# Expert gate and up products: two half products of 64 rows issued side by side, and new step lists

### Which function is being tuned?

```python
g = jnp.einsum('bsh,ehi->ebsi', x, routed_gate)   # h = 192, i = 384
u = jnp.einsum('bsh,ehi->ebsi', x, routed_up)
h = jax.nn.silu(g) * u
out_e = jnp.einsum('ebsi,eih->ebsh', h, routed_down)
```

### Which lines change?

For an even tile the last matmul of gate and the last of up, and for an odd tile the first of each, now take 64 rows: gate those of rows 0 to 63, up those of rows 64 to 127, one right behind the other. An even tile ends with its two half products, an odd tile begins with its own. `fb_gate` and `fb_up` become one tile `fb_twice` that has the input in both halves, and their zero fills go. The three lists are rewritten.

```diff
-            for upper_rows in (..., cs[STATE:128, :], fb_gate[KB:128, :]):
+            for upper_rows in (..., cs[STATE:128, :]):
                 gp.memset(upper_rows, 0.0).then_inc(s_const, 1)
-            gp.memset(fb_up[0:KB, :], 0.0).then_inc(s_const, 1)
...
-                A(fb_up[KB:128, c], mix("t2b", g)[0:KB, c], ACT.Copy)
-                A(fb_gate[0:KB, c], mix("t2b", g)[0:KB, c], ACT.Copy)
+                for rows in (slice(0, KB), slice(KB, 128)):
+                    A(fb_twice[rows, c], mix("t2b", g)[0:KB, c], ACT.Copy)
...
-                for w, (hi_rows, full_sem) in enumerate(((fb_gate, gate_full.sem), (fb_up, up_full.sem))):
-                    M(out[w], gua_hi[w][:, cols], fa_hi[:, c], start=True, stop=False, skip_group_check=True)
+                rows = slice(0, KB), slice(KB, 128)
+                full_sems = gate_full.sem, up_full.sem
+                opens = t % 2 == 1
+                if opens:
+                    for w in range(2):
+                        M(out[w], gub_lo[rows[w], cols], fb_twice[rows[w], c], start=True, stop=False, skip_group_check=True)
+                for w in range(2):
+                    M(out[w], gua_hi[w][:, cols], fa_hi[:, c], start=not opens, stop=False, skip_group_check=True)
                     M(out[w], gua_lo[w][:, cols], fa_hi[:, c], start=False, stop=False, skip_group_check=True)
                     M(out[w], gua_hi[w][:, cols], fa_lo[:, c], start=False, stop=False, skip_group_check=True)
-                    M(out[w], gub_hi[w][:, cols], fb_hl[:, c], start=False, stop=False, skip_group_check=True)
-                    M(out[w], gub_lo[:, cols], hi_rows[:, c], start=False, stop=True, skip_group_check=True).then_inc(full_sem, 1)
+                    ins = M(out[w], gub_hi[w][:, cols], fb_hl[:, c], start=False, stop=opens, skip_group_check=True)
+                    if opens:
+                        ins.then_inc(full_sems[w], 1)
+                if not opens:
+                    for w in range(2):
+                        M(out[w], gub_lo[rows[w], cols], fb_twice[rows[w], c], start=False, stop=True,
+                          skip_group_check=True).then_inc(full_sems[w], 1)
```

More of the change, by code:

```diff
@@ L89 @@
 ORDER = """
[L90 to L94, removed]
+    embed0 xt1 comb0 comb1 embed1 cb0 comb2 norm1 comb3 cb1 f0 h0 f1 xn1 g0 g1 h1 comb4 w0 f2 h2 cb2 xt2 w1 f3 h3 w2
[3 more added lines that the diff above has]
+    t2b cpart store d30 z0 base conv3 route keep d31
 """.split()
@@ L126 @@
 PROLOGUE = """
[L127 to L141, removed]
+    piece0@0 wproj@0 piece1@0 piece2@0 piece3@0 embed0@0 embed1@0 norm1@0 bias@0 piece4@0 xn1@0 piece5@0 piece6@0
@@ new lines @@
+    ta@0 wout@0 tb@0 split@1 piece7@0 dt@0 ga@0 soft0@0 gb@0 x0@0 z0@0 piece8@0 x1@0 x2@0 z2@0 soft1@0 soft2@0
+    soft3@0 conv0@0 soft4@0 soft5@0 soft6@0 bc@0 soft7@0 conv1@0 base@0 soft8@0 conv2@0 z1@0 soft9@0 piece9@0
+    piece10@0 soft10@0 soft11@0 split@2 conv3@0 embed0@1 embed1@1 cum@0 cpart@0 cb0@0 norm1@1 cb1@0 xt2@0 g0@0 g1@0
+    xt1@0 xn1@1 w0@0 xt3@0 xt0@0 cb2@0 ta@1 w1@0 w2@0 tb@1 y0@0 cb3@0 dt@1 cb4@0 w3@0 soft0@1 cb5@0 soft1@1 w4@0
+    soft2@1 soft3@1 s0@0 w5@0 x0@1 y1@0 soft4@1 y2@0 z1@1 soft5@1 s1@0 s2@0 x1@1 soft6@1 x2@1 conv0@1 oa@0 ob@0
@@ new lines @@
+    soft7@1 conv1@1 soft8@1 ga@1 z2@1 gate@0 z0@1 bc@1 soft9@1 conv2@1 soft10@1 soft11@1 glow@0 ss@0 keep@0 cum@1
+    ow0@0 base@1 ow1@0 cpart@1 conv3@1 norm2@0 embed0@2 xt3@1 xn2@0 embed1@2 xt1@1 g1@1 g0@1 gb@1 norm1@2 t2a@0
+    t2b@0 xt2@1 xt0@1 w0@1 cb0@1 f0@0 h0@0 w1@1 cb1@1 f1@0 cb2@1 xn1@2 w2@1 h1@0 route@0 f2@0 y0@1 h2@0 comb0@0 f3@0
+    ta@2 tb@2 comb1@0 h3@0 cb3@1 comb2@0 w3@1 f4@0 s0@1 x0@2 dt@2 h4@0 soft0@2 y1@1 cb4@1 comb3@0 d00@0 cb5@1
+    soft1@2 f5@0 s1@1 x1@2 w4@1 w5@1 x2@2 comb4@0 soft2@2 conv0@2 d01@0 soft3@2 y2@1 h5@0 soft4@2 s2@1 f6@0 comb5@0
@@ L142 @@
+    comb6@0 comb7@0 soft5@2 soft6@2 soft7@2 h6@0 f7@0 z1@2 oa@1 conv1@2 ob@1 h7@0 gate@1 soft8@2 f8@0 f9@0 soft9@2
+    glow@1 store@0 comb8@0 h8@0 comb9@0 soft10@2 ss@1 d10@0 h9@0 ow0@1 ow1@1 d11@0 soft11@2 split@3 bc@2 norm2@1
+    d20@0 f10@0 gb@2 xn2@1 f11@0 z2@2 h10@0 conv2@2 f12@0 h11@0 cum@2 ga@2 d21@0 t2a@1 t2b@1 cpart@2 base@2 d30@0
+    z0@2 conv3@2 route@1 d31@0 keep@1
 """.split()
 EPILOGUE = """
-    xt2@7 xt3@7 xt0@7 f0@6 h0@6 cb0@7 g1@7 f1@6 g0@7 h1@6 store@6 w0@7 w1@7 cb1@7 comb0@6 comb1@6 f2@6 h2@6 comb2@6
@@ L145 @@
[L145 to L149, removed]
@@ L150 @@
-    f9@7 h8@7 h9@7 f10@7 h10@7 d20@7 f11@7 h11@7 d21@7 store@7 d30@7 d31@7 f12@7
+    store@6 xt2@7 xt3@7 f0@6 g0@7 xt1@7 cb0@7 h0@6 f1@6 g1@7 xt0@7 cb1@7 h1@6 w0@7 f2@6 h2@6 w1@7 f3@6 comb0@6 cb2@7
+    comb1@6 h3@6 w2@7 cb3@7 comb2@6 w3@7 f4@6 y0@7 h4@6 w4@7 w5@7 comb3@6 cb4@7 cb5@7 comb4@6 f5@6 s0@7 d00@6 h5@6
+    y1@7 y2@7 f6@6 s1@7 s2@7 comb5@6 f7@6 h6@6 d01@6 h7@6 f8@6 comb6@6 comb7@6 oa@7 comb8@6 gate@7 ob@7 h8@6 comb9@6
+    glow@7 d10@6 ss@7 ow0@7 ow1@7 norm2@7 f9@6 d11@6 h9@6 f10@6 xn2@7 h10@6 f11@6 h11@6 d20@6 t2a@7 t2b@7 d21@6
@@ L151 @@
+    f12@6 f0@7 f1@7 h0@7 h1@7 d30@6 f2@7 f3@7 h2@7 d31@6 route@7 h3@7 f4@7 comb0@7 comb1@7 h4@7 comb2@7 f5@7 d00@7
+    comb3@7 comb4@7 f6@7 h5@7 comb5@7 h6@7 comb6@7 d01@7 comb7@7 f7@7 comb8@7 comb9@7 h7@7 d10@7 f8@7 h8@7 h9@7
+    keep@7 f9@7 d11@7 f10@7 h10@7 d20@7 h11@7 f11@7 d21@7 d30@7 f12@7 d31@7 store@7
 """.split()
@@ L184 @@
 ATANH = (0.9999999999045033, 0.3333333951321292, 0.19999355623646145, 0.14310103700071852, 0.10699280287362169, 0.12196953940444993)
-CONSTS = 24
+CONSTS = 22
 class Count:
@@ L323, in build @@
         fa_hi, fa_lo, fb_hl = sb("fa_hi", [KA, LAST], F16), sb("fa_lo", [KA, LAST], F16), sb("fb_hl", [128, LAST], F16)
-        fb_gate, fb_up = sb("fb_gate", [128, LAST], F16), sb("fb_up", [128, LAST], F16)
+        fb_twice = sb("fb_twice", [128, LAST], F16)
         rl = sb("rl", [128, FULL + 1, ROUTED])
@@ L515, in _ @@
                 pool.wait_ge(s_const, len(fills) + 5 + n)
-            for upper_rows in (w1b_lo[KB:128, :], rb_lo[KB:128, :], bs[STATE:128, :], cs[STATE:128, :], fb_gate[KB:128, :]):
+            for upper_rows in (w1b_lo[KB:128, :], rb_lo[KB:128, :], bs[STATE:128, :], cs[STATE:128, :]):
                 gp.memset(upper_rows, 0.0).then_inc(s_const, 1)
-            gp.memset(fb_up[0:KB, :], 0.0).then_inc(s_const, 1)
             pool.wait_ge(s_const, CONSTS - 3)
```

### What did one profiled run look like?

The page is one execution under the profiler, slowest core; times in us unless marked ns, Lnnn a source line. Parts: engine busy times, 40 slices in busy tenths (PEclk is TensorE's granted clock), DMA queues, the critical chain, the costliest instruction groups (busy, mean ns, idle before and its releaser), DMA issues. The chain is left out here.

```text
span 522.2 us, 11905 instructions; the slowest of 8 cores (518.7 to 522.2 us)
## 1 busy us (share of the span) xinstructions
PE 477.1 (91%) x4272; PEld 357.6 (68%) x4272; DVE 415.8 (80%) x1022; ACT 376.9 (72%) x814; POOL 274.7 (53%) x267
## 2 busy tenths in 40 slices
PE   0869478889999999999999999999999999998995
PEld 0756345766777767876787778776887677776664
DVE  3669978799878998699969997899778987855732
ACT  3157968688778986799679977898687968746531
POOL 8575836235763874276526753476334741653332
PEclk9958669999999999999999999999999999999999
DMA  8672400300003000300012000300010001000100
GB/s 216 226 216 66 121 1 0 115 2 1 1 2 135 3 2 1 134 5 2 2 45 94 2 1 2 137 2 2 1 46 3 1 1 47 3 1 1 53 2 26
DMA packets 7482, 22.50 MB, mean 43 GB/s; under 512 B 960, under 2 KB 1280, under 8 KB 7424
## 3 DMA queue, kind: packets, MB, share of 16 engines
q1 hardware_dynamic: 7424, 21.75, 13.0%
HBM read 16.88 MB, written 2.41 MB: 37 GB/s over the span
## 5 line engine op out<-in xcount | busy, mean ns | idle before, releaser
L607 POOL TENSOR_TENSOR fh_lo<-fh,fh_hi 128x384 f16<-128x384 f32 (+1 forms) x96 | 95.2, 994 | 95.2 <-ACT fh_hi L827 95.0
L1071 DVE SCALAR_TENSOR_TENSOR conv<-xpad,cols,conv 128x392 f32<-128x392 f32 x96 | 76.5, 797 | 2.3
L1625 PE MATMUL down<-down_hi,fh_hi 128*128 128x192 f16 (+1 forms) x300 | 74.0, 247 | 2.6 <-DVE acc L1277 1.7
L1627 PE MATMUL down<-down_hi,fh_lo 128*128 128x192 f16 (+1 forms) x300 | 73.8, 246 | 0.0
L1626 PE MATMUL down<-down_lo,fh_hi 128*128 128x192 f16 (+1 forms) x300 | 73.8, 246 | 0.0
L827 ACT ACTIVATE fh_hi<-fh 128x384 f16<-128x384 f32 (+1 forms) x96 | 50.5, 526 | 11.2 <-DVE fh L1263 7.4
L793 ACT ACTIVATE decay<-mix,ncum 98x196 f32<-98x196 f32 x96 | 41.5, 433 | 12.9 <-PE mix L1488 12.3
L820 ACT ACTIVATE ft<-gate 128x384 f32<-128x384 f32 (+1 forms) x56 | 27.5, 491 | 29.3 <-PE gate L1609 28.8
L1277 DVE SCALAR_TENSOR_TENSOR acc<-down,comb,acc 128x192 f32<-128x192 f32 (+1 forms) x75 | 28.6, 411 | 20.2 <-PE down L1627 20.0
L1358 PE MATMUL mix<-tok_hi,pat_hi 128*128 128x192 f16 x144 | 28.3, 261 | 12.2 <-ACT pat_hi L633 11.9
L1106 DVE SCALAR_TENSOR_TENSOR wgt<-decay,gm 98x588 f32<-98x588 f32 x48 | 36.7, 777 | 0.3 <-ACT decay L794 0.3
(11 more groups left out here) (301 smaller groups left out, 1610.1 us busy)
## 6 DMA issues: line engine op xcount, KB each, us to landing
patches<-in_patches SPq DMA_DIRECT2D x16, 576.0 KB, 6.3
out<-acc SPq DMA_DIRECT2D x8, 288.0 KB, 2.1
acc<-h SPq DMA_DIRECT2D x7, 288.0 KB, 2.4
w_raw<-in_w SPq DMA_DIRECT2D x2, 547.0 KB, 10.9
ft<-in_experts_gate SPq DMA_DIRECT2D x2, 384.0 KB, 4.5
fh<-in_experts_up SPq DMA_DIRECT2D x2, 384.0 KB, 4.2
conv<-in_tok_w SPq DMA_DIRECT2D x1, 576.0 KB, 5.5
y<-in_out_weights SPq DMA_DIRECT2D x1, 576.0 KB, 13.2
```

The lines of the kernel that those rows point to most:

```text
L607: gp.tensor_tensor(fh_lo[:, e % 2, k, c], fh[:, (t - 1) % 2, c], fh_hi[:, e % 2, k, c], ALU.subtract).then_inc(flo_ready.sem, 1)
L1071: ins = V.scalar_tensor_tensor(out, xpad[:, k, :, tap:tap + TOKENS], col["conv_w"][:, TAPS * k + tap:TAPS * k + tap + 1], out, ALU.mult, A ...
L1625: M(out, hi, down_hi[:, w], start=(k == 0), stop=False, skip_group_check=True)
L1627: ins = M(out, lo, down_hi[:, w], start=False, stop=(k == NF - 1), skip_group_check=True)
```

### How fast was the old version?

| | before |
|---|---|
| median of 3 runs | 537.4 us (527.12 to 601.19) |
| profiled execution, its own time | 523.92 us |
| its span on the slowest core | 522.2 us (cores 518.7 to 522.2) |
| PE busy | 477.1 us, 91%, 4272 matmuls |
| DVE, ACT, POOL busy | 415.8, 376.9, 274.7 us |
| PE busy in the first 50 us, the second 50 us | 30.32 us, 36.82 us |
| granted TensorE clock in these two stretches, after them | 0.86, 0.80, then 1.00 |
| longest wait of PE (first `embed`, on ACT's `pat_hi`) | 11.9 us, once |

### What happened to the run time?

Slower: a run takes 1.1% more time than it did.

| | before | after |
|---|---|---|
| median of 5 runs each | 527.12 us (525.76 to 601.19) | 531.94 us (531.25 to 584.54) |
| ratio of the times | 1 | 1.011 (95% interval 1.0083 to 1.0137) |
| profiled execution, its own time | 523.92 us | 533.0 us |
| span, by core | 518.7 to 522.2 us | 524.1 to 531.3 us |
| PE busy on the slowest core | 477.1 us | 481.1 us |

The changed kernel is slower by 1.1%, some 6 us. The ratios leave out the executions far above the others of their kernel (here 537.4 and 601.19 us before, and 584.54 us after, which had one die at a lower clock).

What follows compares the result with a forecast made beforehand. The prediction took TensorE to bound the kernel where the change acts. From some 525 us, about 1 us saved by the matmuls (15.6 - 14) and 2 to 3 us by the lists gave 521 us, range 509 to 534.

Steps and rivals of the forecast that it cites:

- the term for the rewritten lists: Program start (prologue): the rewritten lists also move TensorE's idle time and clock there, a gain of 2 to 3 us.
- the slow side of the forecast: Whole kernel: times above 521 us, up to 534 us in the range; chance 0.09 of slower by over 2%.
- What bounds the kernel: Between 250 and 300 us: TensorE bounds, busy 49.40 of 50 us at full clock, VectorE next at 43.37.
- That two half products of 64 rows run at once: Even and odd tiles' half products: each tile loses one full matmul time, at most 96 x 0.163 = 15.6 us.
- The price of a change of the array's shape: Entering and leaving the half products: some 0.2 us for a visit, taken from matmuls of 64 output columns.
- The 72 visits: Over 48 tile pairs, about half standing together (one visit), the others apart (two): about 14 us of cost.
- the matmuls by themselves save next to nothing: TensorE over all tiles: 15.6 us saved less 14 us for visits, about 1 us saved.
- The strongest way to the other side: Visits cost 0.25 us and more, even tiles hand over gate later, lists add waits in the full stretch: about 537 us.

### Why was the prediction wrong?

**The main cause.** The step that failed is the term for the rewritten lists: the prediction gave them a gain of 2 to 3 us, and they brought a loss of 7.7 us in the first 165 us of the program. One pair of neighbours in the first list did it: `piece4@0` (an expert weight piece, split by ScalarE and GpSimd) was moved ahead of `xn1@0` (the first normalised rows). With that pair alone put back in the changed kernel, it took 523.62 us, 0.9962 of the kernel before (0.9947 to 0.9976), against 1.011 with it. The difference of 1.5% is 7.8 us, and the start of the fourth group's embedding moved by the same: median 162.3 us in the changed kernel, 154.7 with the pair put back, 154.6 in the kernel before. Forecast was 521 us, a gain of some 0.8%, and measured were 531.94 us, a loss of 1.1%. That this lies inside the stated range of 509 to 534 us is luck: the slow side of the forecast stood for dearer changes of shape and for waits in the middle of the program, and the loss came from its start.

**How it costs.** With the piece early, GpSimd ran without a pause from 35.0 to 43.6 us, while VectorE, ahead of the first projection inputs, subtracted the low parts of the output weights from operands in SBUF. The three subtractions took 5.95 us instead of 1.07 (0.41 each when GpSimd is idle), the input `xb_hl` was started at 44.17 us instead of 37.24, TensorE waited for it 8.7 us instead of 2.2, and on most cores the clock granted in the first 100 us was 0.76 instead of 0.83 to 0.86, the wait and the low clock coming together. The Trainium skill's page SBUF — State Buffer, section Who interferes with whom, states that a VectorE instruction with two SBUF inputs contends with a GpSimd instruction that reads SBUF. The Trainium skill's page SBUF — State Buffer, section SBUF: two separate sides, adds that whichever of the two starts first has the shared ports for its whole instruction. The trace agrees: the subtractions took 1.80, 1.79 and 2.52 us on all eight cores, and each ended 0.2 us after a GpSimd operation did.

**Wait and clock.** Up to the start of the fourth group's embedding, TensorE was idle for 39.5 us and busy for 123.6 us in the changed kernel, and idle for 35.5 us and busy for 119.2 us with the pair put back (medians of the cores). So about half of the 7.6 us between them is matmuls that took longer. Two cores of the changed kernel waited as long for `xb_hl` (8.3 us) but were granted a clock of 0.83 in the first 100 us; they were busy for 119 us as with the pair put back, and started the fourth embedding at 159.4 and 159.9 us, the other six, at 0.76 to 0.78, at 161.3 to 164.0 us. By this reading the order by itself costs about 5 us, and the lower clock adds about 3 on the other cores; no run held the clock and changed the order alone. Why the clock stayed high on those two cores is open.

**What bounds the kernel** was read rightly for the stretch it was read in: TensorE was busy 49.29 of 50 us between 250 and 300 us, at the full clock. The error was to note for the start only that TensorE is idle for a third of the time, and then to give a hopeful number without looking at which wait ended there and what stood in front of it in the new list. The new first list has `piece4` ahead of `xn1`.

**That two half products of 64 rows run at once**, which the prediction took over from matmuls of 64 columns, was right: they start 0.01 us apart.

**The price of a change of the array's shape** was right in size: some 0.2 us for a visit, that is the change to 64 rows and back, was forecast from matmuls of 64 columns, and 0.22 us was measured (0.33 us of saving left 0.11). The 72 visits that were counted from the lists are in the trace (144 more changes to or from 64 rows than before). So the forecast that the matmuls by themselves save next to nothing, about 1 us, holds: in the usual turn TensorE was busy for 55.24 us before and after. At like waits a turn was 56.74 us with half products side by side and 56.88 us with full ones, 0.14 us apart, or an estimated 1 us over eight groups.

**What the prediction lacked in the middle** is that a turn's length hangs on waits between VectorE and GpSimd, not on TensorE's sum alone. The usual turn went from 55.83 to 55.52 us by less waiting, but 9 of 32 turns took 56.74 us, and the mean is 55.86 us against 55.79. In each of these nine a VectorE operation on 128x3 took 0.90 us beside GpSimd, in the 23 others 0.15 us. Lists and products also belong together: with the new lists and the old products the usual turn took 57.46 us, with the old lists and the new products 56.55 us, and the kernels 1.0286 and 1.015 of the time before. Neither half's effect can be added to the other's.

**The rest of the sum.** With the pair put back the change is worth 0.4% (about 2 us), where 1 us from the matmuls and 2 to 3 us from the lists had been forecast. Where these 2 us lie is not shown: in the profiled executions of the two kernels the slowest core takes 522.1 and 522.2 us, and the last matmul starts no earlier (516.6 us against 515.7, medians). The strongest way to the other side was stated as 537 us, by dearer visits, a later handover of gate and waits in the full middle; none of these was the cause. Putting the whole first list of before into the changed kernel gave 532.06 us (1.0093): it cures the early wait but starts the fourth group's embedding 3.3 us later in the median than the one swap does and makes the next turn 58 to 59.6 us on all cores. Why that list fits the new turn so badly was not followed further.

### What carries over to other kernels?

When a change rewrites the order of work, look for the first input of the bounding engine in the program's start, and read what each other engine has in front of it there: here short VectorE operations with two SBUF inputs lasted until the GpSimd operation that they met was done (1.8 to 2.5 us instead of 0.41). A saving on a full engine that is paid for by changes of shape is worth only what is left at the ends: count visits, not matmuls. And time the halves of a change on lists made for them, or not at all.

### What did the runs show of the hardware?

- Two matmuls of 64 rows and 384 columns that write two PSUM banks start 0.01 us apart and hold the array for about 0.17 us together, as one full one does. Going from full shape to 64 rows costs 0.10 us more than between equals, and going back 0.09 us more, much as for 64 columns (0.09 and 0.11 us).
- A VectorE subtraction of 128x192 took 1.80 us (median of three) when GpSimd was busy throughout and 0.41 us when it was idle; an operation on 128x3 took 0.90 instead of 0.15 us. One with a single SBUF input met it too: the first scaling of 128x192 (`outw_hi`) took 1.58 us beside GpSimd's `wgub_lo`, and 0.32 us when GpSimd was idle.
- Such a meeting can turn on 0.02 us: GpSimd's `fh_lo` started 21.69 us into both turns shown, VectorE's operation 21.72 us into the long one and 21.70 us into the short one. It goes with two turn lengths in one program (56.74 and 55.52 us) at the same full clock.
